# Reordering two attention loops: products behind the next scores, odd values ahead of transposes, division behind the maximum

### What is the reference?

```python
# first attention: 8 heads of 16; src = ctx, tgt = layernorm(x)
src_key, src_val = split((src @ W_src.T + b_src) * mask)
q = (tgt @ W_tgt.T + b_tgt) * mask
attn = softmax(where(mask == 0, -inf, q k^T / sqrt(16)))          # per head
upd  = attn @ v
x += tanh_gate * (concat([tgt, upd]) @ W_out.T + b_out)

# last attention: 16 heads of 8; no projections
Q = layernorm(x) * 8 ** -0.5;  K, V = split(ctx)
logits = Q K^T + b - 1e12 * (key position >= length)
x += tanh_gate * (softmax(logits) @ V)
```

### What does the change do?

In the first attention TensorE now issues `score(b)` and then the product with values `attend(b - 2)`, where before `attend(b - 1)` stood at the end of the turn, ahead of the next `score`; `turn_sums(b - 2)` moves behind `values(b + 1)`. VectorE does `shift` directly behind `largest`, and `divide` after both. ScalarE does `exponent(b)` in the turn of its scores, behind the copies of x, keys and values, where before `exponent(b - 1)` stood ahead of them in the next turn. In the last attention TensorE issues the odd unit's `values` directly behind the next scores, ahead of `turn_x` and `turn` of the even unit; the even unit's `values` stay at the end. VectorE's maximum is a function of its own, and `norm` with `statistics` stands between the maximum and the subtraction of an odd unit, one unit later than before. ScalarE copies the sums ahead of the query and the transposed exponentials. No operation is added or removed, and no buffer changes.

```diff
@@ -580,11 +580,13 @@
                     if b < NB:
                         score(b)
                     if 1 < b < NB + 2:
-                        turn_sums(b - 2)
+                        attend(b - 2)
                     if b + 1 < NB:
                         turn_x(b + 1)
                         keys(b + 1)
                         values(b + 1)
+                    if 1 < b < NB + 2:
+                        turn_sums(b - 2)
                     if 0 < b <= NB:
                         turn(b - 1)
                     if b + 1 < NB:
@@ -593,8 +595,6 @@
                         project(b - 3)
                     if 1 < b < NB + 2:
                         turn_update(b - 2)
-                    if 0 < b <= NB:
-                        attend(b - 1)
 
             @block.vector
             def _(v):
@@ -656,10 +656,9 @@
                 for b in range(NB + 3):
                     if b < NB:
                         largest(b)
+                        shift(b)
                     if 1 < b < NB + 2:
                         divide(b - 2)
-                    if b < NB:
-                        shift(b)
                     if b + 1 < NB:
                         copy_query(b + 1)
                     if b > 2:
@@ -700,19 +699,18 @@
                     act.wait_ge(upd_turned, b + 1)
                     nc.scalar.copy(updT[:, b % 2, :], K.O[:, b % 2, 0:P]).then_inc(upd_copied, 1)
 
+                copy_x(0)
+                copy_keys(0)
+                copy_values(0)
                 for b in range(NB + 2):
-                    if b == 0:
-                        copy_x(0)
-                        copy_keys(0)
-                        copy_values(0)
                     if b > 1:
                         copy_sums(b - 2)
-                    if 0 < b <= NB:
-                        exponent(b - 1)
                     if b + 1 < NB:
                         copy_x(b + 1)
                         copy_keys(b + 1)
                         copy_values(b + 1)
+                    if b < NB:
+                        exponent(b)
                     if 0 < b <= NB:
                         copy_turned(b - 1)
                     if b > 1:
@@ -2851,12 +2849,16 @@
                     b, h = divmod(u, 2)
                     if u + 2 < UNITS:
                         score(u + 2)
-                    if h == 0 and b + 2 < NB:
-                        turn_x(b + 2)
-                    if h == 1 and b > 0:
-                        turn_sums(b - 1)
-                    turn(u)
-                    if u > 0:
+                    if h == 0:
+                        if u > 0:
+                            values(u - 1)
+                        if b + 2 < NB:
+                            turn_x(b + 2)
+                        turn(u)
+                    else:
+                        if b > 0:
+                            turn_sums(b - 1)
+                        turn(u)
                         values(u - 1)
                 values(UNITS - 1)
                 turn_sums(NB - 1)
@@ -2869,11 +2871,16 @@
                     .then_inc(constants_set, 1)
                 ln_statistics(nc, K, v, ln_chain)
 
+                def grid_of(u):
+                    return scores(u)[:, :, :].rearrange("p a (h k) -> p (a h) k", k=P)
+
+                def largest(u):
+                    v.wait_ge(scores_ready, u + 1)
+                    nc.vector.tensor_reduce(top[:, u % 2, :], grid_of(u), AX.X, ALU.max).then_inc(max_ready, 1)
+
                 def shift(u):
                     s = u % 2
-                    grid = scores(u)[:, :, :].rearrange("p a (h k) -> p (a h) k", k=P)
-                    v.wait_ge(scores_ready, u + 1)
-                    nc.vector.tensor_reduce(top[:, s, :], grid, AX.X, ALU.max).then_inc(max_ready, 1)
+                    grid = grid_of(u)
                     v.wait_ge(max_ready, u + 1)
                     need(v, turned, u - 1)
                     nc.vector.tensor_tensor(exp[:, s, :, :], grid, bc(top[:, s, :].unsqueeze(2), [P, 8, P]), ALU.subtract)\
@@ -2893,15 +2900,20 @@
                     v.wait_ge(x_done, b + 1)
                     nc.vector.bn_stats(K.st6[:, b, :], K.x[:, b, :])
 
+                largest(0)
                 shift(0)
                 for u in range(UNITS):
                     b, h = divmod(u, 2)
                     if u + 1 < UNITS:
+                        largest(u + 1)
+                    if h == 0 and b > 1:
+                        norm(b - 2)
+                        if b > 2:
+                            statistics(b - 3)
+                    if u + 1 < UNITS:
                         shift(u + 1)
-                    if h == 1 and b > 0:
-                        norm(b - 1)
-                        if b > 1:
-                            statistics(b - 2)
+                norm(NB - 2)
+                statistics(NB - 3)
                 norm(NB - 1)
                 statistics(NB - 2)
                 statistics(NB - 1)
@@ -2935,11 +2947,11 @@
                     b, h = divmod(u, 2)
                     if u + 1 < UNITS:
                         exponent(u + 1)
+                    if h == 0 and b > 0:
+                        copy_sums(b - 1)
                     if h == 0 and b + 2 < NB:
                         copy_query(b + 2)
                     copy_turned(u)
-                    if h == 0 and b > 0:
-                        copy_sums(b - 1)
                 copy_sums(NB - 1)
 
             @block.gpsimd
```

### What does the profiler show before the change?

One profiled execution on the slowest core, in us unless ns is written; L12 is line 12 of the kernel. 1 busy time (PEld: TensorE's weight loads), 2 busy tenths in 40 slices (PEclk: granted clock), 3 DMA queues, 4 the chain that ended last, 5 costly groups with the idle time before them and its releaser, 6 DMA issues. The chain is left out here.

```text
span 1496.7 us, 28939 instructions
## 1 busy us (share of the span) xinstructions
PE 1343.7 (90%) x11131; PEld 999.3 (67%) x11139; DVE 1077.6 (72%) x2357; ACT 699.0 (47%) x1099; POOL 571.2 (38%) x594
## 2 busy tenths in 40 slices
PE   2999979999999789999999999999946499999888
PEld 1666656777656478888888888888735255555556
DVE  5677766777688658888888888886646478888632
ACT  0666643445433134444444444444416166677544
POOL 2444437533333333344444444443410144444221
PEclk9999988999999989999999999999977689999889
DMA  6242204331222300000100011100000000000001
GB/s 186 80 143 81 75 1 171 114 114 57 59 58 69 80 16 22 23 22 29 33 23 22 22 37 43 47 9 4 1 10 2 7 12 11 12 12 11 1 21 35
DMA packets 58840, 66.52 MB, mean 44 GB/s; under 512 B 8474, under 2 KB 46084, under 8 KB 58452
## 3 DMA queue, kind: packets, MB, share of 16 engines
q1 hardware_dynamic: 57440, 64.18, 14.2%
q10 hardware_dynamic: 1268, 0.53, 0.1%
HBM read 62.09 MB, written 2.49 MB: 43 GB/s over the span
## 5 line engine op out<-in xcount | busy, mean ns | idle before, releaser
L2192 POOL TENSOR_TENSOR l_exp<-l_exp,l_rec 128x1024 f32<-128x1024 f32 x64 | 121.5, 1898 | 319.3 <-DVE l_rec L2007 319.3
L1866 PE MATMUL J<-l_ctxT,w_wkv 128*128 128x128 f32 x1024 | 125.4, 282 | 8.1 <-DMA l_ctxT<-in_ctxT 8.1
L1866 PEld LDWEIGHTS J<-l_ctxT,w_wkv 128*128 128x128 f32 x1024 | 119.3, 195 | 12.2 <-issue 8.5
L1879 PE MATMUL J<-w_wkv,l_ctxT 128*128 128x512 f32 x256 | 121.0, 595 | 0.0
L2005 DVE TENSOR_REDUCE l_rec<-l_exp 128x8 f32<-128x1032 f32 x64 | 78.6, 1228 | 48.0 <-ACT l_exp L2135 48.0
L1991 DVE TENSOR_REDUCE l_top<-S 128x8 f32<-128x1024 f32 x64 | 78.0, 1219 | 31.1 <-PE S L1906 30.8
L2130 ACT COPY l_qT<-J 128x512 f32<-128x512 f32 x64 | 37.5, 586 | 113.7 <-PE J L1894 113.7
L2919 ACT ACTIVATE l_exp<-l_exp 128x1024 f32<-128x1024 f32 x64 | 68.4, 1068 | 42.3 <-DVE l_exp L2879 42.3
L2121 ACT ACTIVATE l_kT<-J,l_neg_nullk 128x512 f32<-128x512 f32 x64 | 43.5, 680 | 92.7 <-PE J L1866 92.6
L1997 DVE TENSOR_TENSOR l_exp<-S,l_top 128x1024 f32<-128x1024 f32 x64 | 77.9, 1218 | 0.0
L2135 ACT ACTIVATE l_exp<-l_exp 128x1032 f32<-128x1032 f32 x64 | 68.2, 1065 | 19.7 <-DVE l_exp L1997 18.6
(11 more groups left out here) (459 smaller groups left out, 3464.0 us busy)
## 6 DMA issues: line engine op xcount, KB each, us to landing
m_spread<-m_kept SPq DMA_DIRECT2D x32, 512.0 KB, 5.3
l_ctxT<-in_ctxT SPq DMA_DIRECT2D x64, 128.0 KB, 2.8
m_spread<-m_kept SPq DMA_DIRECT2D x32, 256.0 KB, 4.9
l_fold_w<-in_up_w SPq DMA_DIRECT2D x9, 512.0 KB, 3.9
l_fold_w<-in_down_w SPq DMA_DIRECT2D x9, 512.0 KB, 3.8
ctx<-in_ctx SPq DMA_DIRECT2D x8, 512.0 KB, 5.1
x<-in_x SPq DMA_DIRECT2D x4, 512.0 KB, 7.4
l_mask_bc<-in_mask_BxS_fk SPq DMA_DIRECT2D x4, 512.0 KB, 5.7
```

The costliest lines, as they stand in the source:

```text
L1866: m = nc.tensor.matmul(K.J[:, i, t * P:(t + 1) * P], K.w["wkv2"][:, j, f:f + P], ctxT[:, b % 4, j, :], start=(j == 0), stop=(j == 1))
L1879: m = nc.tensor.matmul(K.J[:, 0, :], ctxT[:, b % 4, j, :], K.w["wkv2"][:, j, f:f + 512], start=(j == 0), stop=(j == 1))
L2192: nc.gpsimd.tensor_tensor(exp[:, s, :, 0:P], exp[:, s, :, 0:P], bc(rec[:, s, :].unsqueeze(2), [P, NT, P]), ALU.mult)\
```

### How fast was the old version?

| | before |
|---|---|
| time, median of 3 runs | 1497.14 us (1496.57 to 1500.57) |
| profiled execution | 1498.53 us, span 1496.7 us |
| busy share of the span | PE 90%, PEld 67%, DVE 72%, ACT 47%, POOL 38% |
| 100 to 140 us (first attention), of 40 us | PE 37.74, DVE 29.55, ACT 24.94, POOL 15.87, granted clock 1.00 |
| 1280 to 1320 us (last attention), of 40 us | PE 38.82, DVE 33.34, ACT 27.71, POOL 19.59, granted clock 1.00 |

### What was expected?

TensorE's ordered list was taken to set the pace in both attentions. From 1497.1 us, 5.5 for the first attention and 7 for the last were subtracted, giving 1484.6; predicted 1484.5 us, range 1478 to 1491.

### Faster or slower?

Run time went down by 1.4%.

The changed kernel takes 1477.55 us (median of 4 runs, 1476.98 to 1477.93); the kernel before took 1498.86 us beside it, so the ratio is 0.9855 with a 95% interval of 0.9831 to 0.9879. Beside the later runs the kernel before took 1498.36 us (median of 7) and 1498.98 us (median of 15); all its executions lie between 1495.79 and 1502.71.

The account below looks back on a forecast made before the run.

Parts of the forecast that it names:

- the end of the stage: Both attentions, after the last scores: the forecast sum held no term for it.
- The saved wait: First attention: next scores cover TensorE's wait for the copy of transposed exponentials, nearer 0.4 than 0.32 us a turn.
- the wait on the query: First attention: the next scores wait a little for the query's copy, 0.1 us at most.
- The new wait behind the copy of the sums: First attention: ScalarE copies the sums before x, so the values' matmul waits some 0.17 us more a turn.
- The last attention, forecast at 7 us: Last attention: the wait for the copy of the sums vanishes, 31 times 0.20 to 0.27, about 7 us.
- That only TensorE's list counts: Both attentions: TensorE sets the pace with a fixed list in order, and only waits in that list cost time.
- The case on the other side: Both attentions: early copies of sums cost 0.3 us more per turn than the old waits, about 1506 us; slower 0.04.

Follow-up runs that it names:

- the first part alone: The first attention as in the changed kernel, the last attention as in the kernel before; 1487.78 us, ratio 0.9934.
- the second alone: The last attention as in the changed kernel, the first attention as in the kernel before; 1488.68 us, ratio 0.9941.

### Why was the prediction wrong?

The main cause of the gain: in both attentions TensorE works an ordered list almost without a pause, and the change fills the waits that were left in that list. In the first attention the wait for ScalarE's copy of the transposed exponentials is covered by the next scores, and a turn falls from 5.44 to 5.11 us; in the last attention the wait for the copy of the sums is gone, and a sequence falls from 6.56 to 6.29 us. With the first part alone the kernel took 10.6 us less (1487.78), with the second alone 9.7 less (1488.68). Putting just the products back ahead of the scores made it 1521.56, putting just the last attention's copy of the sums back behind the transposed exponentials 1489.68, against 1477.55 with the change.

Direction and mechanism were right; the forecast of 1484.5 was 7 us too high because terms of its sum were mis-sized. In the first attention the step that failed is the new wait for ScalarE, charged at 0.17 us a turn and measured at 0.04. In both attentions the end of the stage, after the last scores, was put at nothing: it cost 2.5 us in the first and gave 2.3 in the last.

**The saved wait, forecast at 0.4 us a turn, less 0.1 for the wait on the query.** The prediction let the next scores cover TensorE's wait ahead of the products with values. The trace shows, from the start of the update's transposition to the next matmul, 0.59 before and 0.23 after: 0.36 net, what is left of the wait on the query included, against 0.3. The idle time printed before the products, 0.32 us, understates the wait, since records of matmuls overlap: the next scores began 0.23 behind a transposition whose record is 0.27 long. The Trainium skill, Perfetto Trace Analysis, section "Tensor Engine Instruction (MATMUL, LD_WEIGHTS)", says that the end of such a record is estimated and not observed; no run here shows the true end, but a record that ends 0.04 after the next has begun fits it. Start to start is the safer measure.

**The new wait behind the copy of the sums, forecast at 0.17 us a turn.** This is the step that failed in the first attention. The prediction expected that the copy of the sums, now first on ScalarE, would hold up the copy of x and with it the matmuls for the values. It added whole durations: 0.71 us from the products to the copy of the sums and 0.37 for that copy, so 1.08 to the copy of x, where 0.91 would do without it. In the changed kernel the copy of x begins 0.98 behind the products, because neighbours on ScalarE overlap: it begins at 158.16, while the record of the copy of the sums runs from 157.89 to 158.26, 0.10 us past that start. The Trainium skill, ScalarE: Activation LUTs, section "What ACT_TABLE_LOAD costs", says that back-to-back activations overlap by about 93 ns; the trace agrees with 0.10 between these two copies. And without the copy of the sums it would begin at 0.94 and not at 0.91: with the copy of x put first it began 0.37 behind the transposition of x, which begins 0.57 behind the products. That leaves a wait of 0.04 us, and so do the values, which start 0.73 behind the transposition of x in the changed kernel and 0.69 with the copy of x first.

In the kernel before, the values started 0.63 behind it. The other 0.06 comes with the new place of this transposition behind the products, where its record takes 0.33 instead of 0.27. It is paid back: the transposition of the sums, now ahead of eight other transpositions, takes 0.22 of the list where it took 0.28 ahead of that of x. So a turn is 5.44 - 0.36 + 0.04 + 0.06 - 0.06 = 5.12. Putting the copy of x first moved the last scores of the stage from 192.1 to 190.7 us, 0.05 a turn, and left the whole kernel at 1478.30; the forecast term would have given 5.3 us.

**The end of the first attention, not forecast, gave part back.** Up to the last scores the stage gained 10.7 us (169.0 to 158.3), but from there to the last x it took 13.6 us instead of 11.1. Timeline of that end in the changed kernel:

```profile
195.45 1.06 ACT L688 ACTIVATE l_exp<-l_exp 128x1024 f32<-128x1024 f32 x1 [1.54 <-DVE l_exp L629]
...
196.41 0.99 ACT L692 COPY l_expT<-T 128x1024 f32<-128x1024 f32 x1
...
197.46 0.64 PE L549 MATMUL O<-l_expT,l_vx 128*32 128x128 f32 x16 [1.22 <-ACT l_expT L692]
...
199.07 1.91 PE L540 MATMUL T<-w_ident,l_exp 128*128 128x128 f32 x8
```

ScalarE now does the last exponential (L688) ahead of the copy of the transposed exponentials of the sequence before (L692). With no scores left to cover it, TensorE stands idle for 1.22 us ahead of the products (L549). Behind that, the eight transpositions (L540) take 1.91 us at the lower clock (granted 0.50 from 199 to 201 us), where they take 1.04 at the full one. In the profile with the first part alone the end took 12.6 us at full clock, so about 1.5 us is the order and 1.0 the clock. That the stage as a whole missed its forecast by 2.7 us only is luck: its turns gained twice as much as forecast, and its end gave part of it back.

**The last attention, forecast at 7 us, gave 9.6.** The prediction let the wait for the copy of the sums vanish, 0.20 to 0.27 us a sequence. This steady part was right: 0.27 a sequence, and 7.3 us up to the last scores (208.3 to 201.0), the first sequences running at the half clock. What was left out is the end of the stage, from the last scores to the last transposed sums, which is 2.3 us shorter (12.7 to 10.4). The same two lengths came with the first part alone (12.7) and with the second alone (10.4). In the kernel before, TensorE waited 2.03 us there in one place for the copy of the sums; in the changed kernel its longest wait is 0.70. With the copy of the sums alone put back this wait was 1.59 and the end took 11.4 us, at a granted clock of 1.00 like the 10.4 of the changed kernel, so about 1.0 us of the 2.3 hangs on the early copy. The rest lies with the other moves and with the granted clock, which had a mean of 0.87 there before and 1.00 after; no run separates these two.

**That only TensorE's list counts.** The prediction had TensorE set the pace, and only the waits in its list cost time. This holds for where the time is lost, not for what may be left out of the change. With VectorE's division back ahead of the subtraction in the first attention the kernel took 1504.78 us, and a turn 5.98: the lists form one loop, scores, maximum, subtraction, exponential, transposition, copy, products, and an item that VectorE asks for too early waits for TensorE's later one and holds up the rest, here the products by 0.39 us and the scores by 0.36.

**The case on the other side.** That the two copies of sums, now early on ScalarE, would cost 0.3 us more a turn in both stages was summed to about 1506 us; 0.3 in each of two stages of some 31 turns is 18.6 us, so about 1516. It did not come: in the first attention the copy costs 0.04, and in the last the gain hangs on it. How much each of the other moves in the last attention is needed, and that of the exponential on ScalarE in the first, was not run.

**The layers that nothing touched took 2.7 us less in the profile after.** They are the same instructions. Over the profiles of the eight kernels they took 977.9 to 982.5 us: 980.6 before, 978.1 with only the last attention changed, 982.5 with the copy of x first. The difference goes with stretches at the lower of the clock's two levels (1.2 GHz instead of 2.4). By an estimate from the mean granted clock in windows of 4 us, these layers spent some 98 us at the lower level in the kernel before, 91 in the changed kernel and with only the last attention changed, and 108 with the copy of x first. The same place of an untouched layer, by windows (start:end, length, busy time of each engine, then PEclk), in the kernel before:

```profile
394.00:402.00 8.00, 7.34 (x29) 5.59 (x30) 3.53 (x13) 1.76 (x3) 2.48 (x3) 0.59 0.17 49
```

and in the changed kernel:

```profile
386.00:394.00 8.00, 7.51 (x42) 6.56 (x43) 3.87 (x14) 2.01 (x4) 3.47 (x4) 0.79 0.37 97
```

The granted clock has a mean of 0.59 in the one and 0.79 in the other, behind a wait of TensorE of 3.00 and 2.82 us. A difference of this size a forecast cannot hold, but its range must. Whether the change had any part in where these stretches fall was not settled.

Together: 2.7 us from the first attention, 2.6 from the last and 2.9 from untouched parts, less 1.4 because the profiled execution of before took 1498.5 and not the 1497.1 that the forecast started from: 6.8, which is the gap from 1484.5 to the profiled 1477.7.

### What carries over to other kernels?

Where an engine works an ordered list, cover its wait by putting an independent item of the list in between, and then follow the loop through the other engines once: the item moved later on one engine must be asked for later on the others too. Here, leaving VectorE's order in the first attention as it was cost 27 us, more than the whole change gave. Size waits from start to start, and charge a neighbour on ScalarE with its duration less the overlap that the rows show. Look at the end of a stage separately, because an order that hides a wait behind the next item has nothing to hide it behind in the last turn: here it gave back about 1.5 us.

### What did the runs show of the hardware?

Beyond the overlap on ScalarE of 0.10 us, one thing was not expected: how long a stretch at the half clock lasts can differ between executions of the same instructions by as much as one part of the change gave. With the copy of the sums put back in the last attention, one execution took 1499.63 us at a mean granted clock of 0.952, and the other four 1488.64 to 1490.97 at 0.958 to 0.960. In the profile of the long one the granted clock was 0.50, the lower of its two levels (1.2 GHz), from 1190 to 1210 us, and had a mean of 0.69 from 1210 to 1230. Over the first 46.4 us of its last attention the mean was 0.58, against 0.84 in the changed kernel. This attention took 233.8 us against 211.4 with the change, of which its steady turns explain 12. So the sizes of the waits are best read from turns at a granted clock of 1.00, and the worth of a change from several executions.
